# A new head for a convolutional NNMF block on eight cores: load order, weight work, and the order up to the first convolution

## The chip, the cores and the metric

The program runs on the 8 cores of one Trainium2 chip, one image of the batch on each; no data passes between cores. The metric is the device time of an execution in microseconds, that of the slowest core; shown is the median of the runs. A profile is one further execution, and its time need not be the median.

A core has TensorE (PE; weight loads PEld), VectorE (DVE), ScalarE (ACT), GpSimd (POOL) and SyncE (SP), which issues transfers. Each engine works through its own list of instructions in order; waits on semaphores tie the lists together.

## The reference

`x` is (8, 96, 56, 56). Cut to what is computed:

```python
x_norm = layernorm_cf(x, ln1_w, ln1_b)                # over channels
x = x + nnmf_conv2d(relu(x_norm), w_nnmf)
h = layernorm_last(channels_last(x), ln2_w, ln2_b)
xl = xl + gelu(h @ w1 + b1) @ w2 + b2                 # 96 -> 384 -> 96

def nnmf_conv2d(x, weight):                           # 4 groups, 3x3, padding 1
    w = abs(weight); w = w / (w.sum(axis=(1, 2, 3)) + EPS)
    x = x / (x.sum(axis=1) + EPS)
    h = full(1 / 96)
    for _ in range(25):
        recon = conv_transpose2d(h, w)
        ratio = x / (recon + EPS)
        h = h * conv2d(ratio, w)
        h = h / (h.sum(axis=1) + EPS)
    return h
```

## The kernel before

An image lies on 128 partitions as four quadrants of 32 (row modulo 4, 24 channels each), times four groups, row slots and 56 columns. The row slots are cut into strip A (7 slots) and strip B (7 for h, 8 for x and the ratio). A strip of a group is a plane: 392 or 448 elements on a partition. There are 8 planes, written `(s, g)`.

An iteration (`it`) takes each plane through: transposed convolution (TensorE, 16-bit weights `wt_t` in a high and a low part), logarithm and exponential as a first guess of the reciprocal (`recon_log`, `recon_exp`, ScalarE), a Newton step (`newton`, VectorE, L901), x times the guess (`xseed_step`, GpSimd, L364), the ratio (`ratio`, L907), a copy or transfer of the ratio into a second, shifted layout (`copy_ratio`, ScalarE; `shift_ratio`, SyncE), the convolution (`conv`, 32-bit `wt_c`, L469), and h times its result (`product`, L915; L913 in iteration 0). Channel sums are matmuls with a matrix of -1 (`negones`), and `channel_inverse` (L928, L929) and `normalise` divide by them.

The head ahead of the loop: `load_x` brings A's planes on SyncE's queue and B's on ScalarE's, behind the weights. `x_mean`, `variance` and `x_sum` are ones matmuls (L414); 14 matmuls stand ahead of them (L511), the warm-up, whose results nothing reads. `centre` (L840), `scale_to_unit` (L847 to L851) and `affine` make the layer norm; `x_inverse` (L867, L868) and `normalise_x` (L872) divide by the channel sum. The weights are made absolute, summed and divided (L787 to L800), written into `wt_t` by ScalarE (high, L642) and VectorE (low, L808), and transposed (L887) and copied (L820) into `wt_c`. `transposed_first` is the first transposed convolution, of a constant h.

The order is written out by hand: each engine's function below lists its instructions, and nothing is reordered.

## Time and profile before

| | |
|---|---|
| median of 3 runs | 915.53 us (912.54 to 917.45) |
| profiled execution | 916.28 us, span of its slowest core 914.5 us |
| spans of the cores | 904.4 to 914.5 us |
| TensorE busy, of the span | 863.6 us, 94% |
| VectorE, ScalarE, GpSimd busy | 684.2, 565.0, 486.9 us |
| instructions on the slowest core | 17058 |

The span runs from the first to the last instruction of the slowest core; the 1.8 us between it and the profiled time lie around it. A timeline row gives the start, the duration (of all in the row, where it is merged), engine, line, operation, output and inputs, and in brackets the idle time ahead of it with what ended it. A busy TensorE is not one at its peak: the granted clock stands in the windows.

### The profile page before, as it was taken

To read this page: it belongs to the slowest core of one execution; us is meant where nothing else is said; L and a number is where in the kernel's file an instruction comes from. 1 tells how busy PE (TensorE), PEld (TensorE's weight loads), DVE (VectorE), ACT (ScalarE), POOL (GpSimd) and SP (SyncE) were. 2 spreads that over 40 slices of the span, in tenths; PEclk is the share of its full clock that TensorE was granted. 3 is DMA by queue.
4 is the path that set the end of the run, shared out by engine and by line. 5 is a ranking of instruction groups with operands and counts; after the bars stand their busy time and mean duration, and the time that the engine had idled before them with its cause. 6 is when DMAs were issued, how large, how long until landed. Compare 5 with 4: busy or idle time off the path is not lost.

```text
span 914.5 us, 17058 instructions; the slowest of 8 cores (904.4 to 914.5 us)
## 1 busy us (share of the span) xinstructions
PE 863.6 (94%) x6536; PEld 422.3 (46%) x6536; DVE 684.2 (75%) x1328; ACT 565.0 (62%) x1064; POOL 486.9 (53%) x512
## 2 busy tenths in 40 slices
PE   7879999999999999999999999999999999999688
PEld 3425445544544544454454455445445444544234
DVE  5868778877977887797687778779778777877631
ACT  2737567666756765675585677567568566756252
POOL 2137556655755655675575566557557556655000
PEclk9989999999999999999999999999999999999799
DMA  4032113212211321221131122122113112212142
GB/s 114 6 100 65 39 43 74 48 42 57 65 41 42 73 47 43 57 62 38 47 73 38 40 69 52 39 56 64 38 45 73 43 38 66 55 40 51 70 152 77
DMA packets 57857, 52.11 MB, mean 57 GB/s; under 512 B 15440, under 2 KB 57520, under 8 KB 57648
## 3 DMA queue, kind: packets, MB, share of 16 engines
q1 hardware_dynamic: 51552, 48.31, 21.5%
q10 hardware_dynamic: 6224, 2.71, 1.2%
q8 instruction: 51, 0.84, 0.4%
q14 instruction: 30, 0.25, 0.1%
HBM read 6.63 MB, written 4.42 MB: 12 GB/s over the span
## 4 chain that ended last, share of the span: by engine, by line
PE 65%; DMA 11%; DVE 8%; POOL 7%; ACT 5%; issue 2%; SPq 2%; DVEq 0%; POOLq 0%
PE ps L469 35%; PE ps L428 21%; DMA h_odd<-h_even 8%; POOL h_even L380 4%; PE ps L414 3%; PE ps L478 2%; DVE h L932 2%; DVE h L915 2%; POOL usum L375 1%; POOL xseed L364 1%; DVE ps L929 1%; SPq L309 1%; DVE ps L928 1%; PE ps L590 1%; DMA xn<-in_x_shifted_dram 1%
## 5 line engine op out<-in xcount | busy, mean ns | idle before, releaser
L469 PE MATMUL ps<-r_even,wt_c 128*64 128x392 f32 x1200 | 407.8, 495 | 6.1 <-ACT r_odd L678 3.7
L469 PE MATMUL ps<-r_odd,wt_c 128*64 128x392 f32 x1200 | 408.0, 495 | 0.0
L428 PE MATMUL ps<-h_odd,wt_t 128*64 128x392 f16 (+1 forms) x1728 | 323.0, 345 | 16.2 <-DMA h_odd<-h_even 16.1
L428 PE MATMUL ps<-h_even,wt_t 128*64 128x392 f16 (+1 forms) x1728 | 323.0, 345 | 0.0
L364 POOL TENSOR_TENSOR xseed<-xn,seed 128x392 f32<-128x392 f32 (+1 forms) x200 | 214.7, 1090 | 107.9 <-ACT seed L668 97.4
L469 PEld LDWEIGHTS ps<-r_even,wt_c 128*64 128x64 f32 x1200 | 163.0, 137 | 207.3 <-issue 190.7
L428 PEld LDWEIGHTS ps<-h_odd,wt_t 128*64 128x64 f16 x1728 | 185.1, 109 | 147.3 <-DMA h_odd<-h_even 29.9
L380 POOL TENSOR_TENSOR h_even<-h,h_even 128x392 f16<-128x392 f32 x192 | 167.7, 889 | 62.2 <-ACT h_even L688 61.6
L915 DVE TENSOR_TENSOR h<-h,ps 128x392 f32<-128x392 f32 x192 | 105.3, 559 | 110.7 <-PE ps L469 110.1
L428 PEld LDWEIGHTS ps<-h_even,wt_t 128*64 128x64 f16 x1728 | 185.4, 109 | 1.0
L469 PEld LDWEIGHTS ps<-r_odd,wt_c 128*64 128x64 f32 x1200 | 163.3, 137 | 20.8 <-issue 20.8
L907 DVE SCALAR_TENSOR_TENSOR r_even<-ps,xseed 128x392 f32<-128x392 f32 x200 | 117.0, 595 | 37.5 <-POOL xseed L364 33.9
L607 ACT ACTIVATE norm<-ps,guard 128x392 f32<-128x392 f32 (+1 forms) x56 | 33.0, 589 | 152.4 <-PE ps L478 126.7
L372 POOL TENSOR_TENSOR usum<-h 128x392 f32<-128x392 f32 x50 | 50.9, 1017 | 140.7 <-DVE h L915 133.6
L688 ACT ACTIVATE h_even<-h 128x392 f16<-128x392 f32 x192 | 95.9, 524 | 44.6 <-DVE h L932 43.7
L662 ACT ACTIVATE seed<-ps,guard 128x392 f32<-128x392 f32 (+1 forms) x200 | 119.0, 600 | 5.6 <-PE ps L428 2.7
L901 DVE SCALAR_TENSOR_TENSOR ps<-ps,seed 128x392 f32<-128x392 f32 x200 | 114.7, 595 | 2.2 <-ACT seed L668 1.4
L668 ACT ACTIVATE seed<-seed 128x392 f32<-128x392 f32 (+1 forms) x200 | 107.7, 550 | 4.8
L932 DVE SCALAR_TENSOR_TENSOR h<-h,ps 128x392 f32<-128x392 f32 x200 | 105.3, 558 | 3.2
L942 DVE COPY h_odd<-h_even 64x392 f16<-64x392 f16 x144 | 80.5, 559 | 1.9
L375 POOL TENSOR_TENSOR usum<-usum,h 128x392 f32<-128x392 f32 x50 | 50.8, 1017 | 53.5 <-DVE h L915 49.8
L677 ACT ACTIVATE r_odd<-r_even 64x392 f32<-64x392 f32 x100 | 53.0, 530 | 38.5 <-DVE r_even L907 37.2
(80 smaller groups left out, 582.0 us busy)
## 6 DMA issues: line engine op xcount, KB each, us to landing
h_odd<-h_even SPq DMA_DIRECT2D x288, 52.5 KB, 2.0
r_odd<-r_even SPq DMA_DIRECT2D x100, 101.5 KB, 2.1
r_odd<-r_even SPq DMA_DIRECT2D x100, 87.0 KB, 2.2
h_odd<-h_even SPq DMA_DIRECT2D x48, 105.0 KB, 2.3
x_res<-in_x_phases_dram SPq DMA_DIRECT2D x1, 1568.0 KB, 7.1
y_scratch<-h SPq DMA_DIRECT2D x2, 784.0 KB, 7.7
n_scratch<-xn SPq DMA_DIRECT2D x2, 784.0 KB, 5.2
m_n<-n_scratch SPq DMA_DIRECT2D x8, 147.0 KB
```

Of the source, the lines that this page charges most:

```text
L364: pool.tensor_tensor(seed_plane(xseed, g, s), xn_plane(s, g), seed_plane(seed, g, s), ALU.mult)\
L380: pool.tensor_tensor(low, h_plane(s, g), high, ALU.subtract).then_inc(lo_ready[s], 1)
L428: last = pe.matmul(dst[tile:tile + 64], wt_t[:, w_part, g, kx, :, :] .rearrange("p a b -> p (a b)"), src[:, g, h_part, a:e, col:col + W], ...
L469: last = pe.matmul(dst[tile:tile + 64], wt_c[:, g, kx, :, :].rearrange("p a b -> p (a b)"), src[:, g, a:e, kx:kx + W], start=kx == 0, stop ...
L662: act.activation(seed_plane(seed, g, s), recon_bank(s, g), ACT.Ln, bias=guard[:, eps:eps + 1], scale=-1.0).then_inc(recon_logged[s], 1)
L668: act.activation(dst, dst, ACT.Exp, scale=-1.0).then_inc(seed_ready[s], 1)
L688: act.activation(h_even[:, g, 0, h_slots(s), 2:2 + W], h_plane(s, g), ACT.Copy)\
L901: dve.scalar_tensor_tensor(prod, prod, -eps, seed_plane(seed, g, s), ALU.add, ALU.mult)\
L907: dve.scalar_tensor_tensor(r_even[:, g, r_slots(s), 1:1 + W], recon_bank(s, g), 2.0, seed_plane(xseed, g, s), ALU.add, ALU.mult).then_inc( ...
L915: dve.tensor_tensor(h_plane(s, g), h_plane(s, g), conv_bank(s, g), ALU.mult)\
L932: dve.scalar_tensor_tensor(h_plane(s, g), h_plane(s, g), H_SCALE, channel_bank(s), ALU.mult, ALU.mult).then_inc(h_ready[s], 1)
L942: dve.tensor_copy(h_odd[0:64, g, 0, a + 1:e + 1, 2:2 + W], h_even[64:128, g, 0, a:e, 2:2 + W])\
```

## The change

The loop from the second iteration on keeps its order. What is new:

- Loads: A's planes go first, two on each of two queues, then the weights in two halves, then B's planes.
- Weights: VectorE makes their sums after it has centred A, and folds the factor -2^15 into them. Of the six blocks of `wt_t`, GpSimd converts three (high part) and ScalarE three; GpSimd subtracts all six low parts. The transposition goes in six pieces of 32x384 straight into `wt_c`, ahead of the inverses, and `wt_c` now carries the factor too. `product` takes it out: a scalar_tensor_tensor instead of a tensor_tensor, in every iteration.
- Further matmuls of the warm-up's kind (6, 3, 3, 3) between the ones matmuls of the head.
- Two results of A's and B's unit scale go to PSUM instead of SBUF.
- B's inverse, first seeds and first ratio come ahead of A's; the products of x with the inverse (`normalise_x`) are spread among the first ratios; the first transposed convolution of the fourth group moves into the first iteration's convolutions.

```diff
-        def load_x(queue, s):
-            for g in range(GROUPS):
+        def load_x(queue, s, planes):
+            for g in planes:
                 queue.dma_start(xn[:, g, r_slots(s), :], x_shifted[:, g, r_slots(s), :]).then_inc(xn_in[s][g], 16)
+
+        def load_weights(queue, half):
+            part = slice(half * 2 * TAPS * Q, (half + 1) * 2 * TAPS * Q)
+            queue.dma_start(w_raw[:, part], w_taps[:, part]).then_inc(w_in, 16)
...
+            load_x(sp, A, (0, 2))
             sp.dma_start(ln_par[:, :, :], ln_params[:, :, :]).then_inc(ln_par_in, 16)
+            load_weights(sp, 0)
+            load_x(sp, B, (0, 2))
...
+            def taps_of(q, row):
+                first = 3 * (row + 2 - q)
+                return w_nrm[Q * q:Q * (q + 1)].rearrange("p (g t i) -> p g t i", g=GROUPS, i=Q)[:, :, first:first + 3, :]
+
+            def wt_block(part, q, row):
+                return wt_t[Q * q:Q * (q + 1), part, :, :, row, :]
+
+            pool.wait_ge(wt_cleared, 1)
+            pool.wait_ge(h_filled, 1)
+            pool.wait_ge(w_normalised, 1)
+            for n, (q, row) in enumerate(POOL_BLOCKS):
+                pool.tensor_copy(wt_block(0, q, row), taps_of(q, row)).then_inc(wt_high_by_pool, 1)
+            for n, (q, row) in enumerate(POOL_BLOCKS + ACT_BLOCKS):
+                if n < len(POOL_BLOCKS):
+                    pool.wait_ge(wt_high_by_pool, n + 1)
+                else:
+                    pool.wait_ge(wt_high_by_act, n - len(POOL_BLOCKS) + 1)
+                pool.tensor_tensor(wt_block(1, q, row), taps_of(q, row), wt_block(0, q, row), ALU.subtract)\
+                    .then_inc(wt_low_set, 1)
...
+                if it == 0:
+                    xseed_step(it, B, 0)
+                    xseed_step(it, A, 0)
...
+            def warm(n):
+                for _ in range(n):
+                    pe.matmul(ps[:, 0:128], negones[:, :], negones[:, :], start=True, stop=True)
+
+            warm(WARM_UP)
             x_mean(A)
+            warm(6)
+            variance(LN_X, A, r_size(A))
             x_mean(B)
-            variance(LN_X, A, r_size(A))
+            warm(3)
             variance(LN_X, B, r_size(B))
+            warm(3)
             x_sum(A)
-            pe.wait_ge(wt_high_set, len(TAP_BLOCKS))
+            warm(3)
+            x_sum(B)
+            pe.wait_ge(wt_high_by_pool, len(POOL_BLOCKS))
+            pe.wait_ge(wt_high_by_act, len(ACT_BLOCKS))
             pe.wait_ge(wt_low_set, len(TAP_BLOCKS))
             pe.wait_ge(h_filled, 1)
             pe.wait_ge(h_edges_set, 1)
-            transposed_first(A, 0)
-            x_sum(B)
-            transposed_first(B, 0)
-            transposed_first(A, 1)
-            transposed_first(B, 1)
-            transposed_first(A, 2)
-            pe.wait_ge(x_inverted, A + 1)
-            transposed_first(A, 3)
-            pe.wait_ge(x_inverted, B + 1)
-            transposed_first(B, 2)
-            transposed_first(B, 3)
+            for g in range(3):
+                transposed_first(B, g)
+                transposed_first(A, g)
...
                 conv(it, B, 0)
-                for g in range(GROUPS):
+                if it == 0:
+                    pe.wait_ge(x_inverted[A], 1)
+                    transposed_first(A, 3)
+                conv(it, A, 0)
+                if it == 0:
+                    pe.wait_ge(x_inverted[B], 1)
+                    transposed_first(B, 3)
+                for g in range(1, GROUPS):
...
-            act.dma_start(w_raw, w_taps[:, :]).then_inc(w_in, 16)
-            load_x(act, B)
+            load_x(act, A, (1, 3))
+            load_weights(act, 1)
+            load_x(act, B, (1, 3))
...
+            squares(LN_X, A, r_size(A), xn_plane)
             act.wait_ge(ln_par_in, 16)
-            squares(LN_X, A, r_size(A), xn_plane)
-            high_weights(TAP_BLOCKS[:2])
             deviation_seed(LN_X, A, r_size(A), G_LN1)
             squares(LN_X, B, r_size(B), xn_plane)
-            high_weights(TAP_BLOCKS[2:])
+            affine(LN_X, A, xn_plane, ACT.Relu, 0, (0, 1))
             deviation_seed(LN_X, B, r_size(B), G_LN1)
-            affine(LN_X, A, xn_plane, ACT.Relu, 0)
+            affine(LN_X, A, xn_plane, ACT.Relu, 0, (2, 3))
+            high_weights()
             affine(LN_X, B, xn_plane, ACT.Relu, 0)
...
+                    recon_seed(it, B, 1)
                     recon_seed(it, A, 1)
+                if it == 0:
+                    copy_ratio(it, 0)
                     recon_seed(it, A, 2)
-                recon_seed(it, B, 1)
-                copy_ratio(it, 0)
-                recon_seed(it, A, 3)
-                recon_seed(it, B, 2)
-                copy_ratio(it, 1)
+                    copy_ratio(it, 1)
+                    recon_seed(it, B, 2)
+                    recon_seed(it, A, 3)
...
+                dve.tensor_scalar(w_sum[:, :], w_sum[:, :], EPS, -1.0 / W_SCALE, ALU.add, ALU.mult).then_inc(weight_step, 1)
...
             def conv_weights():
-                dve.wait_ge(weight_step, 6)
+                dve.wait_ge(w_normalised, 1)
+                dve.wait_ge(wt_cleared, 1)
                 for q in range(4):
                     for row in range(2):
                         if 0 <= q - row < 3:
                             first = 3 * (q - row)
-                            last = dve.tensor_copy(
+                            last = dve.transpose(
                                 wt_c[Q * q:Q * (q + 1), :, :, row, :],
-                                w_tr[Q * q:Q * (q + 1)].rearrange("p (g t i) -> p g t i", g=GROUPS, i=Q)
+                                w_nrm[Q * q:Q * (q + 1)].rearrange("p (g t i) -> p g t i", g=GROUPS, i=Q)
                                 [:, :, first:first + 3, :])
                 last.then_inc(wt_c_set, 1)
...
+            def unit_scale(ln, seeds, s, slots, eps):
+
+                y = norm_strip(norm, s, slots)
+                t = norm_strip(work, s, slots)
+                product = sum_bank(s, slots) if ln == LN_X else t
                 dve.wait_ge(norm_seed_ready, seeds + 1)
                 step(dve.tensor_tensor(t, y, y, ALU.mult))
-                step(dve.scalar_tensor_tensor(t, deviation_bank(s, slots), -C * eps, t, ALU.add, ALU.mult))
-                step(dve.scalar_tensor_tensor(y, t, 3.0 * C, y, ALU.add, ALU.mult))
+                step(dve.scalar_tensor_tensor(product, deviation_bank(s, slots), -C * eps, t, ALU.add, ALU.mult))
+                last = deviation_bank(s, slots) if ln == LN_X else y
+                step(dve.scalar_tensor_tensor(last, product, 3.0 * C, y, ALU.add, ALU.mult))
+                return last
...
+            weight_sums()
+            normalise_weights()
             centre(LN_X, B, r_size(B), x_mean_done, xn_plane, xn_plane)
-            low_weights(0, TAP_BLOCKS[:2])
-            scale_to_unit(0, A, r_size(A), LN1_EPS, xn_plane)
-            low_weights(2, TAP_BLOCKS[2:4])
-            scale_to_unit(1, B, r_size(B), LN1_EPS, xn_plane)
-            low_weights(4, TAP_BLOCKS[4:])
+            factor = unit_scale(LN_X, 0, A, r_size(A), LN1_EPS)
+            for g in range(GROUPS):
+                dve.scalar_tensor_tensor(xn_plane(A, g), xn_plane(A, g), 0.5 / C, factor, ALU.mult, ALU.mult)\
+                    .then_inc(scaled, 1)
             for col in (0, W + 1):
                 dve.memset(r_even[:, :, :, col:col + 1], 0.0)
                 last = dve.memset(r_odd[:, :, :, col:col + 1], 0.0)
             last.then_inc(r_cleared, 1)
-            dve.wait_ge(r_cleared, 1)
-            dve.transpose(w_tr, w_nrm).then_inc(weight_step, 1)
+            scale_to_unit(LN_X, 1, B, r_size(B), LN1_EPS, xn_plane)
+            conv_weights()
+            clear_halo(B)
             clear_halo(A)
+            x_inverse(B)
+            normalise_x(B, 0)
             x_inverse(A)
             normalise_x(A, 0)
-            normalise_x(A, 1)
-            clear_halo(B)
-            x_inverse(B)
-            normalise_x(B, 0)
-            normalise_x(B, 1)
+            dve.wait_ge(r_cleared, 1)
...
                 if it == 0:
-                    dve.tensor_scalar(h_plane(s, g), conv_bank(s, g), h_fill, None, ALU.mult).then_inc(u_ready[s], 1)
+                    dve.tensor_scalar(h_plane(s, g), conv_bank(s, g), -h_fill / W_SCALE, None, ALU.mult)\
+                        .then_inc(u_ready[s], 1)
                 else:
-                    dve.tensor_tensor(h_plane(s, g), h_plane(s, g), conv_bank(s, g), ALU.mult)\
-                        .then_inc(u_ready[s], 1)
+                    dve.scalar_tensor_tensor(h_plane(s, g), conv_bank(s, g), -1.0 / W_SCALE, h_plane(s, g),
+                                             ALU.mult, ALU.mult).then_inc(u_ready[s], 1)
...
+            def first_ratios():
+                newton(0, B, 0)
+                newton(0, A, 0)
+                ratio(0, B, 0)
+                normalise_x(A, 1)
+                ratio(0, A, 0)
+                normalise_x(B, 1)
+                newton(0, A, 1)
+                normalise_x(A, 2)
+                ratio(0, A, 1)
+                newton(0, B, 1)
+                normalise_x(B, 2)
+                ratio(0, B, 1)
+                newton(0, A, 2)
+                normalise_x(A, 3)
+                ratio(0, A, 2)
+                newton(0, B, 2)
+                normalise_x(B, 3)
+                ratio(0, B, 2)
+                newton(0, A, 3)
+                ratio(0, A, 3)
```

The order of VectorE at the start of the head, before: the weights (L787 to L800) stand ahead of the centring of A and B (L840).

```order
L787 SCALAR_TENSOR_TENSOR m_hid<-m_hid 128x1152
L789 TENSOR_REDUCE w_part<-m_hid 128x36
L791 TENSOR_REDUCE w_sum<-w_part 128x4
L794 TENSOR_SCALAR w_sum<-w_sum 128x4
L796 RECIPROCAL w_inv<-w_sum 128x4
L800 TENSOR_SCALAR h<-m_hid,w_inv 128x288 x4
L840 SCALAR_TENSOR_TENSOR xn<-ps,xn 128x392 x4
L840 SCALAR_TENSOR_TENSOR xn<-ps,xn 128x448 x4
L808 SCALAR_TENSOR_TENSOR wt_t<-h,wt_t 32x12x32 x2
L847 TENSOR_TENSOR work<-norm 128x392
```

VectorE at the same place, now: the centring of A stands first, and the low parts of the weights (L808 before) are gone from VectorE.

```order
L883 SCALAR_TENSOR_TENSOR xn<-ps,xn 128x392 x4
L838 SCALAR_TENSOR_TENSOR m_hid<-m_hid 128x1152
L840 TENSOR_REDUCE w_part<-m_hid 128x36
L842 TENSOR_REDUCE w_sum<-w_part 128x4
L845 TENSOR_SCALAR w_sum<-w_sum 128x4
L847 RECIPROCAL w_inv<-w_sum 128x4
L853 TENSOR_SCALAR h<-m_hid,w_inv 128x288 x4
L883 SCALAR_TENSOR_TENSOR xn<-ps,xn 128x448 x4
L892 TENSOR_TENSOR work<-norm 128x392
```

Strip A's four centrings moved from behind the weights' sums and products to ahead of them; strip B's stay behind.

VectorE at the end of the head, before: one transposition, then A's inverse (halo, two steps, two products of x), then B's.

```order
L887 STREAM_TRANSPOSE h<-h 128x1152
L858 MEMSET xn 32x4x56
L867 SCALAR_TENSOR_TENSOR ps<-ps,norm 128x392
L868 SCALAR_TENSOR_TENSOR norm<-ps,norm 128x392
L872 SCALAR_TENSOR_TENSOR xn<-xn,norm 128x392 x2
L860 MEMSET xn 32x4x56
L861 MEMSET xn 64x4x56
L867 SCALAR_TENSOR_TENSOR ps<-ps,norm 128x448
L868 SCALAR_TENSOR_TENSOR norm<-ps,norm 128x448
L872 SCALAR_TENSOR_TENSOR xn<-xn,norm 128x448 x2
L901 SCALAR_TENSOR_TENSOR ps<-ps,seed 128x392
L907 SCALAR_TENSOR_TENSOR r_even<-ps,xseed 128x7x56
```

VectorE at the end of the head, now: six transpositions into `wt_c`, then both halos, B's inverse with one product and A's with one, two Newton steps (L951) and B's first ratio (L957).

```order
L863 STREAM_TRANSPOSE wt_c<-h 32x12x32 x6
L910 MEMSET xn 32x4x56
L911 MEMSET xn 64x4x56
L908 MEMSET xn 32x4x56
L917 SCALAR_TENSOR_TENSOR ps<-ps,norm 128x448
L918 SCALAR_TENSOR_TENSOR norm<-ps,norm 128x448
L922 SCALAR_TENSOR_TENSOR xn<-xn,norm 128x448
L917 SCALAR_TENSOR_TENSOR ps<-ps,norm 128x392
L918 SCALAR_TENSOR_TENSOR norm<-ps,norm 128x392
L922 SCALAR_TENSOR_TENSOR xn<-xn,norm 128x392
L951 SCALAR_TENSOR_TENSOR ps<-ps,seed 128x448
L951 SCALAR_TENSOR_TENSOR ps<-ps,seed 128x392
```

The work on `wt_c`, six copies behind the second ratio before, now stands ahead of both inverses, and B moved ahead of A.

TensorE's first rows, before (`square` holds the squares for the variance):

```order
L511 MATMUL ps<-negones 128x128 x14
L414 MATMUL ps<-xn,negones 64x392 x8
L414 MATMUL ps<-xn,negones 64x448 x8
L414 MATMUL ps<-square,negones 64x392 x8
L414 MATMUL ps<-square,negones 64x448 x8
L414 MATMUL ps<-xn,negones 64x392 x8
L453 MATMUL ps<-h_odd,wt_t 64x392
```

TensorE's first rows, now:

```order
L546 MATMUL ps<-negones 128x128 x14
L448 MATMUL ps<-xn,negones 64x392 x8
L546 MATMUL ps<-negones 128x128 x6
L448 MATMUL ps<-square,negones 64x392 x8
L448 MATMUL ps<-xn,negones 64x448 x8
L546 MATMUL ps<-negones 128x128 x3
L448 MATMUL ps<-square,negones 64x448 x8
L546 MATMUL ps<-negones 128x128 x3
L448 MATMUL ps<-xn,negones 64x392 x8
L546 MATMUL ps<-negones 128x128 x3
L448 MATMUL ps<-xn,negones 64x448 x8
L487 MATMUL ps<-h_odd,wt_t 64x448
```

A's variance moved ahead of B's mean, groups of warming matmuls came between, and both channel sums stand ahead of the first transposed matmul.

## Rows read from the trace of the kernel before

**Rows 1.** The page's chain that ended last, by line.
```profile
PE ps L469 35%; PE ps L428 21%; DMA h_odd<-h_even 8%; POOL h_even L380 4%; PE ps L414 3%; PE ps L478 2%; DVE h L932 2%; DVE h L915 2%; POOL usum L375 1%; POOL xseed L364 1%; DVE ps L929 1%; SPq L309 1%; DVE ps L928 1%; PE ps L590 1%; DMA xn<-in_x_shifted_dram 1%
```

**Rows 2.** Timeline of VectorE, the marker: first core 0, then core 6.
```profile
68.84 0.57 DVE L929 SCALAR_TENSOR_TENSOR ps<-ps,norm 128x392 f32<-128x392 f32 x1
...
66.84 0.57 DVE L929 SCALAR_TENSOR_TENSOR ps<-ps,norm 128x392 f32<-128x392 f32 x1
```

**Rows 3.** The list of cores: span and mean granted clock.
```profile
core 0: 914.5 us, clock 0.985
...
core 6: 912.5 us, clock 0.986
```

**Rows 4.** Timeline of TensorE, core 0: start, us, line, tiles, [idle before].
```profile
1.64 5.23 PE L511 MATMUL ps<-negones 128*128 128x128 f32 x28 [1.64 <-DVE negones L772]
...
12.36 5.55 PE L414 MATMUL ps<-xn,negones 128*64 128x392 f32 x20 [1.18 <-DMA xn<-in_x_shifted_dram]
17.74 2.80 PE L414 MATMUL ps<-square,negones 128*64 128x392 f32 x16
...
47.89 0.54 PE L469 MATMUL ps<-r_even,wt_c 128*64 128x392 f32 x1 [1.85 <-DVE wt_c L820]
...
57.77 0.91 PE L469 MATMUL ps<-r_even,wt_c 128*64 128x392 f32 x1 [3.74 <-ACT r_odd L678]
```

**Rows 5.** Timeline of VectorE, core 0, the head and the first ratios.
```profile
7.42 1.36 DVE L787 SCALAR_TENSOR_TENSOR m_hid<-m_hid 128x1152 f32<-128x1152 f32 x1 [3.68 <-DMA m_hid<-in_w_taps_dram]
...
10.85 1.21 DVE L800 TENSOR_SCALAR h<-m_hid,w_inv 128x288 f32<-128x288 f32 x4
14.05 1.99 DVE L840 SCALAR_TENSOR_TENSOR xn<-ps,xn 128x392 f32<-128x392 f32 x4 [2.00 <-PE ps L414]
...
21.78 0.57 DVE L847 TENSOR_TENSOR work<-norm 128x392 f32<-128x392 f32 x1 [0.57 <-ACT norm L610]
...
23.58 2.00 DVE L851 SCALAR_TENSOR_TENSOR xn<-xn,norm 128x392 f32<-128x392 f32 x4
...
32.89 1.38 DVE L887 STREAM_TRANSPOSE h<-h 128x1152 f32<-128x1152 f32 x1
...
34.54 0.57 DVE L867 SCALAR_TENSOR_TENSOR ps<-ps,norm 128x392 f32<-128x392 f32 x1
...
35.75 1.04 DVE L872 SCALAR_TENSOR_TENSOR xn<-xn,norm 128x392 f32<-128x392 f32 x2
...
41.03 1.79 DVE L872 SCALAR_TENSOR_TENSOR xn<-xn,norm 128x448 f32<-128x448 f32 x2
...
45.02 2.81 DVE L820 COPY wt_c<-h 32x384 f32<-32x384 f32 x6
...
50.16 1.09 DVE L872 SCALAR_TENSOR_TENSOR xn<-xn,norm 128x392 f32<-128x392 f32 x2
...
58.09 0.63 DVE L907 SCALAR_TENSOR_TENSOR r_even<-ps,xseed 128x448 f32<-128x448 f32 x1
```

**Rows 6.** Windows, core 0: length, busy by engine, granted clock, transfer share, GB/s.
```profile
0.00:8.00 8.00, 5.96 (x32) 5.23 (x32) 2.69 (x15) 1.28 (x1) 4.64 (x20) 1.00 0.69 164
...
58.00:64.00 6.00, 6.00 (x22) 2.11 (x22) 1.72 (x4) 1.11 (x2) 2.02 (x2) 0.54 0.63 245
```

**Rows 7.** Timeline of ScalarE, core 0.
```profile
29.59 2.72 ACT L629 ACTIVATE xn<-xn,ln_par 128x448 f32<-128x448 f32 x4 [0.25 <-DVE xn L851]
...
38.36 0.63 ACT L607 ACTIVATE norm<-ps,guard 128x448 f32<-128x448 f32 x1 [5.02 <-PE ps L414]
...
59.29 0.58 ACT L678 ACTIVATE r_odd<-r_even 64x448 f32<-64x448 f32 x1
```

**Rows 8.** Timeline of GpSimd, core 0.
```profile
40.79 1.02 POOL L364 TENSOR_TENSOR xseed<-xn,seed 128x392 f32<-128x392 f32 x1 [35.61 <-ACT seed L668]
```

**Rows 9.** Groups by line and shape, VectorE: busy us, mean ns, idle before.
```profile
L915 DVE TENSOR_TENSOR h<-h,ps 128x392 f32<-128x392 f32 x192 | 105.3, 559 | 110.7 <-PE ps L469 110.1
L932 DVE SCALAR_TENSOR_TENSOR h<-h,ps 128x392 f32<-128x392 f32 x200 | 105.3, 558 | 3.2
```

124 lines of the change are left out of this document (57 added, 67 removed).

## The prediction

> **What bounds the kernel now.** I read the chain of waits first. Over the whole span TensorE's matmuls lead it [rows 1]: L469, the convolution, and L428, the transposed convolution. That is the steady part, 24 of 25 iterations, and the change leaves their order alone. So I went to the list of cores, then to the timelines of the head on the slowest core, 0.
>
> A marker splits the run: L929, the second step of strip A's channel inverse in the first iteration. On core 0 it starts at 68.84 us, on core 6 at 66.84 [rows 2]. The spans are 914.5 and 912.5 [rows 3], so the rest takes 914.5 - 68.84 = 845.7 us on core 0 and 912.5 - 66.84 = 845.7 on core 6. The slowest cores are slow through their head alone, and a head that is the same on every core makes the time about marker + 845.7.
>
> In the head TensorE waits. Its 14 warm-up matmuls end at 1.64 + 5.23 = 6.87, but the last plane of strip A arrives only at 12.36 [rows 4]. Centring of A starts on VectorE at 14.05, the weights having been worked from 7.42 on [rows 5]. The first convolution starts at 47.89; at 57.77 another begins after 3.74 us without work, and its matmuls are 0.91 long instead of 0.54 [rows 4]. The granted clock is 0.54 between 58 and 64 [rows 6], so mostly the 1.2 GHz level, which follows that pause. The release of the later plane is ScalarE's last copy of a ratio, ending at 59.29 + 0.58 = 59.87 [rows 7], after VectorE's last ratio at 58.09 + 0.63 = 58.72 [rows 5].
>
> **The change, walked step by step (core 0).**
>
> Loads. Strip A, four planes of 196 KB, now stands ahead of weights and B on both queues. In the first 8 us the core received 164 GB/s, 1.31 MB [rows 6], more than strip A's 0.8 MB, so A is complete before 8 us, and the warm-up's end sets the start. Bounds: 6.87 if it is there by then, 12.36 if nothing moves; I take 6.9. Sixteen ones matmuls of 392 columns take 2.80 [rows 4]: mean of A ready at 9.7.
>
> VectorE. Centring A takes 1.99 [rows 5]: 9.8 to 11.8. The weights took from 7.42 to 10.85 + 1.21 = 12.06 [rows 5], 4.6 us: to 16.4. TensorE meanwhile does six warming matmuls (6/14 of 5.23 = 2.2, to 11.9), A's variance (2.80, to 14.7) and B's mean (2.80 x 448/392 = 3.2, to 17.9). So centring B waits 1.5 us for it and, at 1.99 x 448/392 = 2.3, ends at 20.2. The three steps of A's scale take 23.58 - 21.78 = 1.8 and the four products 2.00 [rows 5]: 24.0. Four clears, 0.4. B's seeds are due then (B's squares end at 20.6, its variance at 21.4, two activations of A, then the logarithm and exponential, at about 24.7). B's steps and products are the same times 448/392, 4.3: 29.0.
>
> Transpositions. Removed are one of 128x1152, 1.38 us, and six copies, 2.81 [rows 5]; added are six of 32x384, ahead of the inverse. By elements each is 1.38 x 384/1152 = 0.46, 2.8 in all. Bounds: 2.4, at the rate of the four weight products (1.21 for 4 x 288 elements [rows 5]); or each as long as the large one, 8.3. I take 2.8, as the large row is the same operation: 31.8.
>
> Inverses, B first. ScalarE's four activations of B take 2.72 [rows 7], start when VectorE has scaled B's first plane (27.3), and end at 30.0; seeds of A then B follow, twice 0.63 + 0.6 [rows 7]: 32.5. VectorE clears three halos (0.8), to 32.6, so both arrive together. B's inverse is 35.75 - 34.54 = 1.2 [rows 5] times 448/392, 1.4, and one product 0.6: 34.6; A's 1.2 and 0.5: 36.3. Two Newton steps and the first ratio of B, 0.5 to 0.6 each: 38.0. ScalarE's two copies, 1.1: the first convolution starts at 39.1, against 47.89.
>
> First ratios. From there to the last ratio VectorE has 21 instructions: 12 of 392 elements at 1.04/2 = 0.5 [rows 5] and 9 of 448 at 0.55, together 11.0. To this come waits. A product of x and norm reads two SBUF tensors; the pair at 41.03 took 1.79 while GpSimd's product ran from 40.79 to 41.81 [rows 5, 8], against 1.04 at 35.75 with GpSimd idle, about 0.65 more. Six such products now stand between GpSimd's. Bounds: none waits, 0; each waits out a whole product of 1.02, 6.1. I take three at 0.6, 1.8, since GpSimd also has its own waits, and 0.9 for a seed of B's third plane, whose matmuls now stand behind the convolution of A's first: last ratio at 38.0 + 13.7 = 51.7, copy done at 52.9, against 59.87.
> The Trainium skill (GPSIMD Engine Reference, Specifications) says that GpSimd shares its SBUF interfaces with VectorE, in contention with VectorE instructions that have two SBUF inputs. The 1.79 us pair agrees. By that rule alone all six could pay, and the end would be 4.3 later than mine.
>
> Rest of the iteration. From the copy to the marker took 68.84 - 59.87 = 9.0, of which about 1.9 is the low clock: 59.87 to 64 is 4.1 us at 0.54, which full speed does in 2.2. In the new order TensorE's pauses are shorter (about 2.5 us, against 3.74), since two groups of transposed matmuls fill them. Bounds: no loss, 7.1; all of it, 9.0. I take 7.1: marker at 60.0.
>
> Weights on GpSimd. Three conversions and three subtractions, at most 1.02 each [rows 8] as 32x384 is a little less than 128x392, run from 16.4 to 22.5; three more follow ScalarE's blocks. TensorE needs them at 30.5. Hidden, with some 3 us to spare.
>
> Product with a factor, 192 times in 24 iterations: TENSOR_TENSOR 559 ns; SCALAR_TENSOR_TENSOR on the same tiles 558 [rows 9]. Zero. Bounds: -1 to +10 ns each; VectorE's h at L915 is 2% of the chain [rows 1], 18 us or 33 of them, so at most 0.3 us.
>
> **Sum.** Marker 68.84 to 60.0: -8.8 us. The profiled execution took 916.28, its span 914.5 and 1.8 around it; it lay 0.75 above the median 915.53. 916.28 - 8.8 = 907.5; against the median, 906.7.
>
> **Rivals.**
> 1. No loss to sharing, so -1.8: 904.9. For it: the pair of x products at 50.16 took 1.09, close to the free 1.04 [rows 5]. Against: the new order interleaves them closely.
> 2. All six products wait, and the clock falls again: +4.3 + 1.9, a gain of 2.6, 912.9. For it: rows 5 and 8, and the 3.74 us pause. Against: GpSimd waits for x itself, so it cannot be busy always.
> 3. GpSimd's first instruction of a kind costs much more than a later one. The trace has its first TENSOR_TENSOR at 40.79 with 1.02 us [rows 8], after 35 idle us, so a loading there may have been hidden. If the first conversion and the first subtraction took some 6 us more each, the low parts would end at about 34, TensorE's first transposed group 4 later, and VectorE's Newton step (due 36.3) 2 later: 908.7. The Trainium skill (GPSIMD Engine Reference, Instruction dispatch) has about 6 us for the first call of a freshly loaded kernel; no run here shows it.
> 4. Strip A doesn't come earlier (two queues share the engines alike): mean at 13 instead of 9.7, +3.3: 910.0. Against: 164 GB/s.
> 5. Slower: the new product in each iteration. If it were about 1 us instead of 0.56, 33 on the chain make +14.5, and the time is 921. It turns slower from 8.8/33 = 0.27 us more each. Against: 558 ns for the same kind.
>
> **Chances.** Forecast 0.54 (its own range 905.3 to 909.5), rival 1 0.18, rival 2 0.12, rival 3 0.07, rival 4 0.05, rival 5 0.04. Half a per cent, about 4.6 us, is what a measurement can tell: faster is below 911.0, which holds for the forecast and rivals 1, 3 and 4, 0.84; rival 2 makes no difference that can be told, 0.12; slower 0.04. Range: upward, transpositions at 8.3 add 5.5 (912.2) and sharing in full adds 4.3 (911.0); downward, rival 1 without the 0.9 for the seed is 904.0, and without the wait for B's mean 902.5. I take 903 to 911.5, which leaves most of rival 2 and rival 5 out.
>
> **What would show it.** In the trace of after: x's mean on TensorE right behind the warm-up, centring A near 10; the six transpositions near 0.46; the first convolution near 39; the marker's counterpart near 60 on every core, and cores closer together than before; the granted clock between 45 and 56 near 1; the product at 0.56. A first convolution later than 43, or an iteration longer than before, would make the prediction wrong.

## The result, and the profile after

The changed kernel takes 903.31 us (median of 6 runs, 902.85 to 905.8), the kernel before 915.61 in the same series; the ratio is 0.9875, 95% interval 0.9853 to 0.9896. The medians are of all executions; one of the six before (961.09 us) and one each in five of the series below ran in a slower state, which the ratios (of means) leave out, and without them no median given here moves by more than 0.4 us. The forecast was 906.7 in a range of 903 to 911.5. Total and direction fit, the total just inside the range, and yet one step of the sum was wrong: the rest of the run, forecast as unchanged, became shorter, by 5.9 us in its 24 iterations, and the head alone turned out to be worth less than the 8.8 us put on it.

The page of the changed kernel, of its slowest core 7: the span, TensorE's instruction queue, the chain by line, and the groups of TensorE's transposed convolution and VectorE's product (busy us, mean ns | idle before).
```profile
span 900.4 us, 17119 instructions; the slowest of 8 cores (893.6 to 900.4 us)
...
q8 instruction: 51, 0.84, 0.4%
...
PE ps L503 35%; PE ps L462 27%; DMA h_odd<-h_even 4%; PE ps L448 3%; DVE h L983 3%; PE ps L512 2%; DVE h L966 2%; POOL h_even L408 2%; DVE ps L980 1%; POOL usum L403 1%; DVE ps L979 1%; POOL xseed L392 1%; PE ps L632 1%; PE ps L617 1%; DVE h_odd L993 1%
...
L462 PE MATMUL ps<-h_odd,wt_t 128*64 128x392 f16 (+1 forms) x1728 | 322.8, 344 | 8.6 <-DMA h_odd<-h_even 8.4
...
L966 DVE SCALAR_TENSOR_TENSOR h<-ps,h 128x392 f32<-128x392 f32 x192 | 106.0, 562 | 107.4 <-PE ps L503 107.1
```
The same group in the kernel before, on the page of its core 0:
```profile
L428 PE MATMUL ps<-h_odd,wt_t 128*64 128x392 f16 (+1 forms) x1728 | 323.0, 345 | 16.2 <-DMA h_odd<-h_even 16.1
```
Against [rows 1], the transfers of h_odd fall from 8% of the chain to 4%. L462 is the old L428: its matmuls are as long as before (344 against 345 ns), but TensorE waits 8.4 us for these transfers in place of 16.1. That is in the loop, which the change left alone.

The head. First TensorE's timeline on core 7, for [rows 4]; then VectorE's, for [rows 5] and [rows 2] (start, us, line, operation):
```profile
1.63 6.00 PE L546 MATMUL ps<-negones 128*128 128x128 f32 x28 [1.63 <-DVE negones L822]
7.57 2.85 PE L448 MATMUL ps<-xn,negones 128*64 128x392 f32 x16
10.35 1.60 PE L546 MATMUL ps<-negones 128*128 128x128 f32 x12
...
40.28 0.51 PE L503 MATMUL ps<-r_even,wt_c 128*64 128x392 f32 x1 [1.61 <-ACT r_odd L721]
...
50.74 0.54 PE L503 MATMUL ps<-r_even,wt_c 128*64 128x392 f32 x1 [2.12 <-ACT r_odd L721]
```
```profile
10.47 1.99 DVE L883 SCALAR_TENSOR_TENSOR xn<-ps,xn 128x392 f32<-128x392 f32 x4 [6.73 <-PE ps L448]
...
17.79 2.22 DVE L883 SCALAR_TENSOR_TENSOR xn<-ps,xn 128x448 f32<-128x448 f32 x4 [0.80 <-PE ps L448]
19.93 1.12 DVE L892 TENSOR_TENSOR work<-norm 128x392 f32<-128x392 f32 x1
...
29.50 3.23 DVE L863 STREAM_TRANSPOSE wt_c<-h 32x384 f32<-32x384 f32 x6
...
39.85 1.18 DVE L922 SCALAR_TENSOR_TENSOR xn<-xn,norm 128x448 f32<-128x448 f32 x1
...
47.25 0.63 DVE L951 SCALAR_TENSOR_TENSOR ps<-ps,seed 128x448 f32<-128x448 f32 x1 [1.03 <-ACT seed L711]
...
52.13 0.63 DVE L957 SCALAR_TENSOR_TENSOR r_even<-ps,xseed 128x448 f32<-128x448 f32 x1
...
60.67 0.57 DVE L980 SCALAR_TENSOR_TENSOR ps<-ps,norm 128x392 f32<-128x392 f32 x1
```
Strip A's mean stands right behind the warm-up, the centring moves from 14.05 to 10.47, the first convolution from 47.89 to 40.28, the marker (L980, before L929) from 68.84 to 60.67. On the other cores the marker lies between 59.2 and 61.0; before it lay between 62.3 and 68.8.

The rest, from the marker to the end of the span, was 841.2 to 845.8 us by core (median 843.1) and is 834.4 to 839.7 (838.5). Of this the 24 iterations up to the last marker took 772.8 to 776.0 and take 766.0 to 769.9; the tail behind them has not shortened (68.9 and 69.6 in the median).

### The profile page after: what moved, and what is told of

The parts are those of the page before. It is cut to its first block, busy times and chain, and to the rows that moved or that the text cites. A ratio compares the mean times of both kernels' runs of the same rounds, so it can differ in the third digit from the quotient of the medians.

```text
span 900.4 us, 17119 instructions; the slowest of 8 cores (893.6 to 900.4 us)
## 1 busy us (share of the span) xinstructions
PE 863.2 (96%) x6566; PEld 421.1 (47%) x6566; DVE 680.5 (76%) x1321; ACT 562.1 (62%) x1061; POOL 493.6 (55%) x521
## 4 chain that ended last, share of the span: by engine, by line
PE 71%; DVE 11%; DMA 6%; ACT 5%; POOL 4%; issue 2%; SPq 1%; DVEq 0%; POOLq 0%
PE ps L503 35%; PE ps L462 27%; DMA h_odd<-h_even 4%; PE ps L448 3%; DVE h L983 3%; PE ps L512 2%; DVE h L966 2%; POOL h_even L408 2%; DVE ps L980 1%; POOL usum L403 1%; DVE ps L979 1%; POOL xseed L392 1%; PE ps L632 1%; PE ps L617 1%; DVE h_odd L993 1%
## 5 line engine op out<-in xcount | busy, mean ns | idle before, releaser
L462 PE MATMUL ps<-h_odd,wt_t 128*64 128x392 f16 (+1 forms) x1728 | 322.8, 344 | 8.6 <-DMA h_odd<-h_even 8.4
L462 PE MATMUL ps<-h_even,wt_t 128*64 128x392 f16 (+1 forms) x1728 | 322.8, 344 | 0.0
L503 PEld LDWEIGHTS ps<-r_even,wt_c 128*64 128x64 f32 x1200 | 161.1, 136 | 217.3 <-issue 195.3
L392 POOL TENSOR_TENSOR xseed<-xn,seed 128x448 f32<-128x448 f32 (+1 forms) x200 | 214.1, 1087 | 74.8 <-ACT seed L711 62.1
L462 PEld LDWEIGHTS ps<-h_odd,wt_t 128*64 128x64 f16 x1728 | 185.2, 109 | 139.7 <-DMA h_odd<-h_even 22.3
L408 POOL TENSOR_TENSOR h_even<-h,h_even 128x392 f16<-128x392 f32 x192 | 167.8, 889 | 62.3 <-ACT h_even L731 61.7
L966 DVE SCALAR_TENSOR_TENSOR h<-ps,h 128x392 f32<-128x392 f32 x192 | 106.0, 562 | 107.4 <-PE ps L503 107.1
L462 PEld LDWEIGHTS ps<-h_even,wt_t 128*64 128x64 f16 x1728 | 185.2, 109 | 1.2
L503 PEld LDWEIGHTS ps<-r_odd,wt_c 128*64 128x64 f32 x1200 | 161.1, 136 | 11.0 <-issue 11.0
L957 DVE SCALAR_TENSOR_TENSOR r_even<-ps,xseed 128x392 f32<-128x392 f32 (+1 forms) x200 | 117.0, 595 | 34.8 <-POOL xseed L392 31.5
L705 ACT ACTIVATE seed<-ps,guard 128x448 f32<-128x448 f32 (+1 forms) x200 | 118.2, 600 | 2.3
L951 DVE SCALAR_TENSOR_TENSOR ps<-ps,seed 128x392 f32<-128x392 f32 (+1 forms) x200 | 114.5, 595 | 1.8 <-ACT seed L711 1.0
L711 ACT ACTIVATE seed<-seed 128x448 f32<-128x448 f32 (+1 forms) x200 | 107.7, 550 | 4.8
```

The costliest lines, as they stand in the source:

```text
L392: pool.tensor_tensor(seed_plane(xseed, g, s), xn_plane(s, g), seed_plane(seed, g, s), ALU.mult)\
L408: pool.tensor_tensor(low, h_plane(s, g), high, ALU.subtract).then_inc(lo_ready[s], 1)
L462: last = pe.matmul(dst[tile:tile + 64], wt_t[:, w_part, g, kx, :, :] .rearrange("p a b -> p (a b)"), src[:, g, h_part, a:e, col:col + W], ...
L503: last = pe.matmul(dst[tile:tile + 64], wt_c[:, g, kx, :, :].rearrange("p a b -> p (a b)"), src[:, g, a:e, kx:kx + W], start=kx == 0, stop ...
L705: act.activation(seed_plane(seed, g, s), recon_bank(s, g), ACT.Ln, bias=guard[:, eps:eps + 1], scale=-1.0).then_inc(recon_logged[s], 1)
L711: act.activation(dst, dst, ACT.Exp, scale=-1.0).then_inc(seed_ready[s], 1)
```

## What the loop's 6 us are: theories

An iteration is short when nothing is late: the shortest is 31.65 us in both traces, the mean 32.3 before and 32.0 after. What varies is how late the low parts of h_odd arrive, which SyncE moves from partition to partition of SBUF, 14 transfers in an iteration. The median lands 2.0 us after its issue. Counting those that took over 2.5 us, with the packets of queue q8 (TensorE's instructions: 51 packets of 16 KB) beside them:
```
          transfers over 2.5 us    of these, beside a q8 packet
core          0    5    7              0    5    7
before       48   47   44             47   47   44
after        32   35   36             32   34   36
```
Not every transfer beside a packet is late: of the 336 on core 0, 82 before and 75 after have a q8 packet beside them in the 2 us behind their issue.

The **fetch theory** follows. Each fetch brings 16 KB, 256 instructions of 64 bytes, and delays a transfer that is under way. The traces have 508 records of TensorE in each iteration, so there are two fetches in each, and they drift by 4 instructions from one iteration to the next. What counts is where in the iteration they fall. The change put 15 warming products into the head, and each is two weight loads and two passes: 60 instructions more, 15 iterations of drift. Ahead of the loop's first such transfer TensorE has 663 records before and 723 after.

Two rivals: the new form of the product frees something in the loop (product theory); or the cores, now 1.8 us apart and not 6.5, disturb each other less (step theory).

The Trainium skill (Runtime: NRT & Kernel Launch, Instruction fetch mechanics) says that the instruction memory is refilled in blocks of 16 KiB, 256 instructions, and that crossing such a boundary is mostly hidden. The 51 packets agree with the block. What the fetch costs TensorE itself can't be read here, as every iteration holds two; that something of it isn't hidden, for the transfers beside it, the experiments show.

## Experiments

**Shift the fetches in the old kernel.** The kernel before, with 60 instructions more:
```diff
+            for _ in range(15):
+                pe.matmul(ps[:, 0:8], negones[:, :], negones[:, 0:8], start=True, stop=True)
             x_mean(A)
```


> The kernel before, with 15 tiny matrix products of 8 columns behind its 14 warming ones, and nothing else: TensorE then has the same number of instructions ahead of the loop as in the changed kernel (60 more: each is two weight loads and two passes), while the head keeps the old order. The rest is the time from strip A's channel inverse in iteration 0 to the end of the span, 841 to 846 us by core in the kernel before and 834 to 840 in the changed one. Fetch theory (the rest fell because TensorE's instruction fetches, of 16 KB each, now fall at other places of an iteration and delay fewer low-part transfers of h_odd): the head stays as it was, iterations 1 to 6 take 31.7 us each, the rest falls to 836-840 us, the time to about 910 us. Product theory (the new form of the product in the loop) and step theory (the cores now run in step, 1.8 us apart and not 6.5, and crowd the transfers less): rest unchanged at 841-846 us, time 915 us.

Measured: 907.18 us, ratio 0.992 (0.990 to 0.9941). The rest is 833.1 to 838.1 us (median 836.5, before 843.1), iterations 1 to 6 take 31.65 to 31.67 in the median. The page shows the wait as short as in the changed kernel:
```profile
L428 PE MATMUL ps<-h_odd,wt_t 128*64 128x392 f16 (+1 forms) x1728 | 323.2, 345 | 8.4 <-DMA h_odd<-h_even 8.3
```
The old head and the old product give the shorter loop: against the product theory. The step theory is not settled by it, as the markers lie only 2.8 us apart here. Two expectations missed. On three cores the rest came out below the 836 to 840 us expected. And the head did not stay as it was: the marker came at 65.0 to 67.8 in place of 62.3 to 68.8 (median 67.4 against 64.4). The 30 short passes are weight loads above all and held TensorE on core 1 for 3.82 us, and the matmuls behind them ran at a low clock:
```profile
7.26 3.82 PE L513 MATMUL ps<-negones 128*128 128x8 f32 x30
11.01 8.77 PE L414 MATMUL ps<-xn,negones 128*64 128x392 f32 x32
```
So this run took longer than it would have for the loop alone.

**Take the warming out.** The changed kernel without its 15 added products (warm(6) and three times warm(3) deleted):

> The changed kernel without its 15 added warming products (6 and three times 3); TensorE has as many instructions as in the kernel before, the cores still start their heads early and in step, and the product has its new form. Fetch theory: the rest goes back to 841-846 us and the time rises by about 5 us, to 908-909 us. Product theory and step theory: the rest stays at 834-840 us. Either way the head shows what the warming products bring there: the prediction put them at about nothing on the path, with a granted clock that may be low in the first convolutions; if the clock falls earlier, strip A's inverse comes 1 to 3 us later.

Measured: 909.64 us, 0.9949 (0.993 to 0.9967). The rest is back at 841.6 to 848.0, the iterations at 773.3 to 777.0, and the wait is as long as in the kernel before:
```profile
L462 PE MATMUL ps<-h_odd,wt_t 128*64 128x392 f16 (+1 forms) x1728 | 322.7, 344 | 17.8 <-DMA h_odd<-h_even 17.6
```
The cores are 1.2 us apart and the product has its new form, and still the loop is long: against both rivals. The head is not worse, marker 59.2 to 60.4 (with warming 59.2 to 61.0): only core 4 shows a low clock in the first convolutions, and five cores do with the warming. For the head the warming was worth nothing that shows; what it gave was 60 instructions.

**Shift further.** The changed kernel with tiny(3) and three times tiny(4), products of 8 columns, behind the four warm() calls:

> The changed kernel with 15 tiny products of 8 columns more, in the same four pauses (3, 4, 4, 4), each pause having more than 0.5 us to spare: 60 more instructions of TensorE once again. Fetch theory: the fetches move as far again against the iterations, by about 13 iterations' drift; iterations 13 to 19 should now look as iterations 0 to 6 of the changed kernel do (31.7 us each), and the rest differs from 834-840 us by 2 us or more, most likely downward, to 830-837 us (an estimate: the fetch places of the first 13 iterations occur in neither trace). Product theory and step theory: the rest stays at 834-840 us and the time at 903 us.

Measured: 897.2 us, 0.9812 (0.9793 to 0.983); rest 831.9 to 835.3, iterations 13 to 21 at 31.66 to 31.67 in the median. The last of the run of short iterations moved from 6 to 21, by 15, as 60/4 asks (some 13 were expected).

**The product alone.** In the kernel before:
```diff
-                    dve.tensor_tensor(h_plane(s, g), h_plane(s, g), conv_bank(s, g), ALU.mult)\
+                    dve.scalar_tensor_tensor(h_plane(s, g), conv_bank(s, g), 1.0, h_plane(s, g),
+                                             ALU.mult, ALU.mult)\
```


> The kernel before with the loop's product alone in its new form: scalar_tensor_tensor with the PSUM bank as first operand and the factor 1.0, in place of tensor_tensor. No engine has an instruction more or less. Product theory: the rest falls to 836-840 us, the time to about 910 us. Fetch theory and step theory: the rest stays at 841-846 us and the time at 915 us, since the mean of the instruction was 562 ns after against 559 before.

Measured: 913.54 us, 0.9994 (0.9984 to 1.0005), rest 842.2 to 845.1. The product theory falls, and the forecast's zero for the new form stands.

**Hold the fetches still.** Four instructions more in an iteration make 512, two fetches exactly:
```diff
             def conv(it, s, g, between=None):
                 pe.wait_ge(r_by_act, nth(it, g))
+                if s == B:
+                    pe.wait_ge(wt_c_set, 1)
...
-            warm(6)
+            warm(3)
```


> The changed kernel with one instruction more of TensorE in each of strip B's four convolutions of an iteration: a wait on wt_c_set, which has been set since the head, so it never waits. An iteration had 508 TensorE instructions, now 512, and a fetch brings 256 (16 KB of 64 bytes): the fetches should now stand still against the iterations. Three of the six warming products behind strip A's mean are left out (12 instructions fewer), which should put the fetches where iterations 0 to 6 of the changed kernel had them. Fetch theory: all 24 iterations take 31.65-31.75 us, the iterations sum to 761 us (766 to 770 in the changed kernel), the rest is 829-833 us, the time 892-895 us. Against it would be: iterations as in the changed kernel, or longer by four waits each of some 50 ns (time 903-908 us).

Its counterpart has the same loop, with warm(6) and all three warm(3) deleted and WARM_UP = 2:

> The changed kernel with the same four added instructions in each iteration, but with its 15 added warming products left out and 2 in place of 14 of the first ones: 108 instructions fewer ahead of the loop, which should hold the fetches where iterations 11 to 14 of the kernel without the added warming had them (32.3 to 32.8 us each). Work and order of the loop are those of the clear variant. Fetch theory: all 24 iterations are long, 32.3-32.8 us, in sum 776-785 us, the rest 845-856 us, the time 909-918 us, some 20 us above the clear variant. If the fetches don't matter: time as the clear variant but for the head.

Measured: 896.12 us, 0.9809 (0.9792 to 0.9826), against 913.21, 0.9992 (0.9981 to 1.0003). The clear variant beats both kernels: its interval lies below that of the changed one. The first time is 1 us above what was expected; the tail took up to 71.0 us, and iterations 3 and 7 stayed at 32.0 though TensorE's fetches fall there as in the others, for a reason that stays open. The two are 17 us apart, not 20, and the rest of the hit variant, 842.2 to 854.2 us, reaches below the 845 expected. Iterations in sum: 760.6 to 762.2 against 775.7 to 783.2. Each iteration, median of the cores, and where the fetches fall in it (us behind the iteration's first h_odd transfer, core 0, iterations 1 to 22):
```
iteration   0    1    2    3    4    5    6    7    8    9   10   11   12 ... 22   23     fetches at
before    32.2 32.2 31.7 31.7 31.8 31.9 31.8 31.9 32.7 32.3 32.5 32.7 32.4 ... 32.0 32.4   0.8+13 drifting to 4.5+20
after     31.7 31.7 31.7 32.0 31.7 31.7 31.7 32.4 31.9 32.2 32.3 32.1 32.3 ... 32.0 32.7   10.5+27 drifting to 2.1+16
held clear31.8 31.7 31.7 32.0 31.7 31.7 31.7 32.0 31.7 31.7 31.7 31.7 31.7 ... 31.7 31.7   10.2-10.8 and 27.0-27.6
held hit  32.6 32.7 32.4 32.7 32.6 32.7 32.4 32.9 32.5 32.5 32.4 32.4 32.4 ... 32.3 32.5   3.5-3.8 and 15.0-18.0
```
The drift is gone in both. The two pages' line of the wait, first the clear variant, then the hit one:
```profile
L462 PE MATMUL ps<-h_odd,wt_t 128*64 128x392 f16 (+1 forms) x1728 | 323.2, 344 | 1.4 <-DMA h_odd<-h_even 1.4
```
```profile
L462 PE MATMUL ps<-h_odd,wt_t 128*64 128x392 f16 (+1 forms) x1728 | 322.7, 344 | 23.3 <-DMA h_odd<-h_even 23.3
```
How a fetch does it shows in the transfers of one stretch (queue: packets, MB, share; issues: KB each, median us to landing). First the hit variant, core 7, 422.5 to 427.2 us, and the row of TensorE's timeline in it; then the clear variant, core 1, the same seven transfers at 416.7 to 421.4, where q8 has no row:
```profile
q8 instruction: 1, 0.02, 1.2%
...
h_odd<-h_even SPq DMA_DIRECT2D x5, 52.5 KB, 2.0
h_odd<-h_even SPq DMA_DIRECT2D x2, 105.0 KB, 3.1
```
```profile
426.65 0.36 PE L462 MATMUL ps<-h_odd,wt_t 128*64 128x392 f16 x1 [0.94 <-DMA h_odd<-h_even]
```
```profile
q1 hardware_dynamic: 501, 0.36, 31.2%
...
h_odd<-h_even SPq DMA_DIRECT2D x5, 52.5 KB, 2.0
h_odd<-h_even SPq DMA_DIRECT2D x2, 105.0 KB, 2.3
```
The 3.1 is the median of a large transfer that took 2.31 us and one that took 3.87. The latter, issued at 422.73, had its first part down after 2.07 us, fifteen of its sixteen after 2.35, and the last only at 426.60, with the fetch at 424.44 for 0.92, and there TensorE goes on (426.65). Its like in the clear variant had its first part down after 2.06 and its last after 2.31. So one part in sixteen waits, as if behind the packet on one of the 16 engines. The first small transfer behind it also has one late part (3.07 us in all, fifteen down after 1.88). Between 425.3 and 426.3 only 14 packets start on the core, and the packets of the second small one begin at 426.4, some 0.9 us later than in the clear variant; all its parts are late (2.89). The Trainium skill (DMA: Bandwidth & Descriptors, Queues, rings and completion order) has each engine take turns between queues a whole packet at a time; the two landings agree with that, and no run here shows the turns themselves. A late transfer costs only where TensorE waits for it: the clear variant still has 24 to 27 a core over 2.5 us (the hit one 62 to 71), with a wait of 1.4 us in all on its slowest core (23.3).

**Count or warming?** The held, clear variant with no added warming product, and instructions of another kind in their place:
```diff
-            warm(6)
+            for _ in range(96):
+                pe.wait_ge(ones_set, 5)
...
-            warm(3)
...
```


> The clear variant (512 TensorE instructions in an iteration) without any added warming product; the instructions that these made up are put back as 96 waits on ones_set, long since at its value, behind strip A's mean (two waits make one instruction: 48, so that TensorE has exactly as many instructions ahead of the loop as in the clear variant). Fetch theory: only the number counts, so the iterations stay at 31.7 us each, 761 us in sum, the rest 829-833 us, the time 893-897 us as in the clear variant; the head as in the kernel without warming (inverse at 59.2 to 60.3 us), at most 1 to 2 us later if the waits outlast the pause of 2 us in which they stand. If instead the warming products themselves brought the gain, by the clock or otherwise: iterations of 32.0 to 32.4 us, 768 to 777 us in sum, and 902-910 us.

Measured: 897.29 us, 0.9831 (0.9817 to 0.9844), iterations 760.6 to 762.3 in sum, wait at L462 0.1 us. With the number as it was, the loop stays short without the warming. The head came 2.4 us later than in the clear variant in the median (marker 61.4 to 63.3), somewhat more than expected: the 48 instructions stretched the pause behind strip A's mean to 3.24 us on core 1 (1.30 without any), the clock fell behind it, and the variance took 5.50 in place of 2.85.

**The changed kernel again,** in that series:

> The changed kernel itself once more, so that the variants stand beside it on one chip and in one series. By every theory: 902-906 us, the iterations 766 to 770 us in sum, the rest 834-840 us.

Measured: 901.62 us, 0.9871 (0.9853 to 0.989); iterations 766.8 to 768.9, one core's rest at 839.5 the longest. The median lies 0.4 below the expectation.

**Is the new head needed?** The kernel before with the four waits, and 7 and 6 products of 64 by 8 columns ahead of variance(LN_X, B) and x_sum(A):

> The kernel before, its head in the old order, with the four waits in each iteration (512 TensorE instructions) and 13 tiny matrix products (64 columns of weights, 8 of data) in TensorE's pauses of 1.7 and 2.1 us ahead of strip B's variance and strip A's sum, which put the fetches within one iteration's old drift of where the clear variant has them. Fetch theory: the iterations are 31.7 us each and 761 us in sum (773 to 776 in the kernel before), the rest 829-833 us; strip A's inverse of iteration 0 stays where the kernel before has it, 62 to 69 us; the time is 898-902 us, so that the fetch places alone, without any of the change, bring as much as the change did with them. If the new head were needed for the gain in the loop (cores in step): iterations 770 us or more in sum, time 908-915 us.

Measured: 898.43 us, 0.9842 (0.982 to 0.9865); marker 62.0 to 67.0, rest 826.2 to 830.8, iterations 760.0 to 760.7. The wait is nearly gone:
```profile
L428 PE MATMUL ps<-h_odd,wt_t 128*64 128x392 f16 (+1 forms) x1728 | 322.6, 344 | 1.1 <-DMA h_odd<-h_even 0.8
```
The step theory falls here too: with the old head, cores 5 us apart, the loop is as short. Four waits in an iteration and 13 tiny products in the old kernel gain as much as the whole change, by the ratios 3 us more, though the intervals still meet (0.9865 and 0.9853).

**Parts of the head.** First the old loads in the changed kernel: load_x(sp, A, (0, 1, 2, 3)) on SyncE's queue, the two halves of the weights and then load_x(act, B, (0, 1, 2, 3)) on ScalarE's.

> The changed kernel with the loads as before: SyncE's queue takes strip A's four planes, ScalarE's queue the weights (in two halves, as the changed code waits for two) and then strip B's four planes. All else as in the changed kernel, TensorE's count of instructions too. The prediction's reading: strip A's mean waits for its planes again, the centring of A starts at 11.7-14.1 us as in the kernel before in place of 9.5-10.7 us, all behind it moves with it, and strip A's inverse of iteration 0 comes 2 to 3 us later (62-64 us); rest 834-840 us; time 905-907 us. Rival: the weights, which now land first, were what the head waited for, and the centring moves without the inverse: time 903 us.

Measured: 903.28 us, 0.9886 (0.9866 to 0.9905). Centring at 11.5 to 12.5, marker 61.2 to 62.7, median 2.0 us later: the forecast's mechanism, at the low end of its size, and the rival falls. But the time hardly shows it: the ratio lies 0.0011 to 0.0015 above the changed kernel's two (0.9875 and 0.9871), 1.0 to 1.4 us, less than the intervals can tell. In the profile the rest was 2 us shorter in the median (836.4), the iterations by 1.1, the tail by 0.8.

Then GpSimd's share given back: TAP_BLOCKS all to ScalarE, and VectorE subtracts ahead of its transpositions,
```diff
+            for n, (q, row) in enumerate(ACT_BLOCKS):
...
+                dve.wait_ge(wt_high_by_act, n + 1)
+                dve.tensor_tensor(..., ALU.subtract).then_inc(wt_low_set, 1)
             conv_weights()
```


> The changed kernel without GpSimd's share in the weights: ScalarE makes all six high parts, VectorE the six low parts, ahead of its six transpositions. By the rows of before (548 ns for one low part) VectorE's path grows by 6 x 0.55 = 3.3 us at 29.5 us; the one product that took 1.12 us beside GpSimd in place of 0.57 lies ahead of strip B's scaling and gives 0.5 us back only if it is on the path. Strip A's inverse of iteration 0 comes 2.8 to 3.4 us later (62.5-64 us), the time is 905.5-907 us with the rest unchanged. Rival: GpSimd's work beside VectorE costs as much as it saves, the inverse stays within 1 us and the time at 903 us.

Measured: 904.6 us, 0.9903 (0.9883 to 0.9922). VectorE's row of core 1 has the cost as sized:
```profile
27.92 3.22 DVE L931 TENSOR_TENSOR wt_t<-h,wt_t 32x384 f16<-32x384 f32 x6
```
The marker comes 2.7 us later in the median (62.5 to 63.3), just short of the expected 2.8. By the ratios the time is 2.6 to 2.9 us longer than the changed kernel's, though 904.6 is below the 905.5 expected; in the profile the rest is 1.6 us shorter again.

## Why the prediction came out as it did

**The step that failed** is "the time about marker + 845.7", the rest taken as a constant that the change leaves alone. Two cores with 845.7 looked like a constant. The other six have 841.2 to 845.8, and core 5 had 845.8 with its marker at 64.0: its slowness was in the rest, not in the head. The rest held some 15 us of waiting for late transfers (24 iterations of 32.3 against 31.65 at best), and the warming products, priced at nothing outside the head, moved the fetches (iterations 774.5 us before, 768.6 after, 776.5 with the products taken out). The loop's own order had not changed.

**The head was overpriced as time.** On the slowest cores the marker moved by 8.2 us (68.84 to 60.67), close to the 8.8 forecast; but in the median by 4.4 (64.4 to 60.0). The forecast was summed on core 0, and cores 0 and 6 were the odd ones: from centring to the first convolution they took 33.8 and 32.9 us, the other six 31.2, with strip B's sum in a stretch of low clock (4.31 and 4.17 us; 3.20 on core 1). With the fetches about alike in both, the new head is worth 914.68 - 909.64 = 5.0 us (without its warming, fetches as before), or 898.43 - 896.12 = 2.3 (both held clear; two series, by their ratios 3.0). The 12.3 measured are the head's share and the 6 of the loop. That the total lay near the forecast is luck: one error covered the other. It lies outside the forecast's own 905.3 to 909.5 and nearest to rival 1's 904.9, whose condition did not hold.

**Step by step**, core 7 after against the forecast:
- Loads: mean from 7.57 (forecast 6.9; the warm-up took 6.00), centring at 10.47 (9.8). Held.
- Six warming products 1.60 (2.2), strip B's wait for its mean 0.80 (1.5). Each 0.6 to 0.7 too dear: 5.23/14 for one product was too much, 0.27 it took.
- The first product of A's scale took 1.12 beside GpSimd, not 0.57: sharing at a place where none was forecast.
- Transpositions 3.23 for six, 0.54 each (0.46, 2.8 in all). By elements was too cheap by 0.4; the bound of 8.3 was far off.
- First convolution 40.28 (39.1), last ratio done at 52.13 + 0.63 = 52.76 (51.7), both some 1.1 late. Three of the six interleaved products waited (1.18, 1.25, 1.20), and B's third plane waited 1.03 for its seed (0.9): both as forecast, and rivals 1 and 2 fall on it (of rival 2 the low clock came, below). So does a reading of the Trainium skill's sharing rule (GPSIMD Engine Reference, Specifications) by which all six pay.
- Clock: the forecast had it near 1 from 45 to 56. On five cores it fell behind a pause of 2.1 us (2.12 ahead of 50.74 on core 7), on the other three, behind the same pause, it did not; a window of core 7 (length, busy by engine, granted clock, transfer share, GB/s):
```profile
52.00:58.00 6.00, 5.97 (x30) 2.04 (x26) 2.90 (x6) 1.10 (x2) 2.03 (x2) 0.76 0.74 186
```
In place of 0.54 in [rows 6], 0.76. From centring to marker the cores took 49.7 to 49.8 us without the low stretch and 50.1 to 50.3 with it, so it cost about 0.45; from the last copy (53.91) to the marker it is 6.8 (7.1 forecast).
- Weights on GpSimd: no first-call price. GpSimd's timeline, for [rows 8]:
```profile
17.16 1.50 POOL L379 CAST wt_t<-h 32x384 f16<-32x384 f32 x3 [11.98 <-DVE h L853]
18.74 3.08 POOL L385 TENSOR_TENSOR wt_t<-h,wt_t 32x384 f16<-32x384 f32 x3
```
Three conversions in 1.50 and three subtractions in 3.08 us, the first of each among them: rival 3 falls. Its 34 left out the three subtractions behind ScalarE's blocks, some 3 us more, so it was also priced too low. Rival 4 falls on the centring, rival 5 on 562 ns.

**Left open.** Why the rest is 1 to 2 us shorter where the head is later (old loads, weights given back, the old head held clear) was not tested; part of it is the tail, 67.9 us in the median with the old head held clear and 69.8 with the new one. So the 2.3 to 5.0 us for the head are no sharper than that.

## What to carry to other kernels

Before a steady loop is called unchanged, compare its iterations one by one and with the best of them: a spread with a floor is a loss that a change elsewhere can move. Where a long unrolled stream drives short transfers, count the bottleneck engine's instructions per iteration; if they are near a multiple of a fetch, a few satisfied waits hold the fetches still, and some instructions ahead of the loop choose the place. And price a head on all cores, not on the slowest one, and any gain in a change by undoing its parts, as the 15 warming products show: they did nothing measurable that they were put there for, and brought about half the gain (0.9949 without them, 0.9875 with).

## What the runs showed of the hardware

- A fetch of 16 KB of TensorE's instructions, 0.9 to 1.3 us on its queue in the median of a core, can delay SBUF-to-SBUF transfers under way: in the stretch shown, from between 1.9 and 2.3 us to between 2.9 and 3.9, with one of sixteen parts late in two transfers and all parts in the third. Two of them in an iteration are worth 31.7 or 32.5 us by place alone, 19 us in 24 iterations (761.1 and 780.2 in the median).
- A wait on a semaphore that already has its value is an instruction of the stream (two such waits in a row make one), and one in each of four convolutions cost nothing that the iterations show. The 96 in a row are 48 records, which start some 106 ns apart (7.47 to 12.44 us on core 1, from beside the mean's matmuls to near the end of the 3.24 us pause).
- In the first convolutions TensorE went to its lower clock behind a pause of 2.1 us on five of eight cores and not on three. In the kernel with 30 passes of 8 columns ahead of strip A's mean it did so behind them (0.67 mean granted clock from 11 to 20 us on core 1).
